# Token shift ahead of the feed-forward: a transfer within SBUF in place of two TensorE products

### What does this kernel compute?

```python
def shift_token(t):
    t1, t2 = jnp.split(t, 2, axis=-1)
    t2 = jnp.pad(t2, ((0, 0), (1, 0), (0, 0)))[:, :-1]
    return jnp.concatenate([t1, t2], axis=-1)

def _layer(x, wqkv, qs, ksc, wo, lg, lb, w1, b1, w2, b2):
    ...
    x = x + o @ wo
    h = shift_token(x)
    mu = h.mean(-1, keepdims=True)
    var = h.var(-1, keepdims=True)
    h = (h - mu) / jnp.sqrt(var + 1e-05) * lg + lb
    h = h @ w1 + b1
    a, g = jnp.split(h, 2, axis=-1)
    h = a * jax.nn.gelu(g, approximate=False)
    x = x + h @ w2 + b2
    return x
```

### What was edited?

The two products leave TensorE. `y1` becomes 3 x 64 columns wide for each sequence: VectorE writes the first half of the features to columns 0 to 63 and the second half to columns 128 to 191, and a transfer started by SyncE copies the second half of rows 0 to 126 to columns 64 to 127 of rows 1 to 127, for the two sequences of a pair. Row 0 of those columns is set to zero once. The moments become a step `hm` of their own, apart from `hs`, which is the transfer alone. Moments and normalisation read SBUF and not PSUM. The bank of `hs` is no longer there. The sum behind the first layer's feed-forward, one VectorE operation of 256 columns, becomes two of 128. The whole list `ORDER` is another one (only three of its lines are shown on each side).

```diff
+DHALF = D // 2
...
-PARTS = {"attn": "norm yT pq pk pv ss rot tq tk scores sm nm pT o wo", "ff": "hs xn hT gu down", "pre": "vprime agg rounding",
+PARTS = {"attn": "norm yT pq pk pv ss rot tq tk scores sm nm pT o wo", "ff": "hs hm xn hT gu down", "pre": "vprime agg rounding",
...
-    quant.2 hT.3.1.0 hs.3.1.1 gu.3.1.0.0 xn.3.1.1 gu.3.1.0.1 gu.3.1.0.2 dT.2 hc.2.0 hc.2.1 hT.3.1.1 hc.2.2 hc.2.3
-    gu.3.1.1.0 gu.3.1.1.1 gu.3.1.1.2 h.2.0 h.2.1 hq.2.0 hqT.2.0 hq.2.1 down.3.1.0 hqT.2.1 h.2.2 h.2.3 hq.2.2 hqT.2.2
-    hq.2.3 down.3.1.1 hqT.2.3 ffn.2 vs.3 ks.3 qs.3 z_moments.3 zn.3 zT.3 qc.3 kc.3 s1.3 s2.3 p1.3 p2.3 vc.3 p1T.3
+    o.3.7 wo.3.6 wo.3.7 quant.2 hT.3.1.0 hm.3.1.1 gu.3.1.0.0 hs.3.1.1 gu.3.1.0.1 xn.3.1.1 gu.3.1.0.2 dT.2 hc.2.0
+    hT.3.1.1 hc.2.1 hc.2.2 hc.2.3 gu.3.1.1.0 gu.3.1.1.1 gu.3.1.1.2 down.3.1.0 h.2.0 h.2.1 hq.2.0 hqT.2.0 hq.2.1
+    down.3.1.1 hqT.2.1 h.2.2 h.2.3 hq.2.2 hqT.2.2 hq.2.3 hqT.2.3 ffn.2 vs.3 ks.3 qs.3 z_moments.3 zn.3 zT.3 qc.3
...
-    if name == "hs":
-        return ("xn", *unit[1:])
...
-        y1 = sb("y1", [128, LAYERS, NB, 128])
+        y1 = sb("y1", [128, LAYERS, NB, 3 * DHALF])
...
+            def shift_tokens(g, l, pair):
+
+                a, b = 2 * pair, 2 * pair + 2
+                banks.wait_for(sp, g, read=[("wo", NB * l + n) for n in range(a, b)])
+                if g:
+                    hn_ready.wait(sp, g - 1, PAIRS * l + pair + 1)
+                shifted_in[l, pair].raised_by(sp.dma_start(y1[1:T, l, a:b, DHALF:D], y1[0:T - 1, l, a:b, D:D + DHALF]))
...
+            pool.memset(y1[0:1, :, :, DHALF:D], 0.0)
...
-                "hs": feed_forward_deviations,
+                "hm": feed_forward_deviations,
...
+            def unshifted(l, b):
+                return y1[:, l, b, :].rearrange("p (c d) -> p c d", c=3)[:, 0:3:2, :]
...
-                ins = dve.tensor_tensor(y1[:, l, b, :], u, y0[:, g % 2, b, :], ALU.add)
+                ins = dve.tensor_tensor(unshifted(l, b), u.rearrange("p (c d) -> p c d", c=2),
+                                        y0[:, g % 2, b, :].rearrange("p (c d) -> p c d", c=2), ALU.add)
...
-                return lambda b: banks.of(g, ("hs", l, pair))[:, (b % 2) * 128:(b % 2) * 128 + 128]
+                return lambda b: y1[:, l, 2 * pair + b % 2, 0:D]
...
-                banks.wait_filled(dve, g, ("hs", l, pair))
+                shifted_in[l, pair].wait(dve, g, 1)
...
-                banks.frees(g, ("hs", l, pair), normalise(g, PAIRS * l + pair + 1, shifted(g, l, pair), xn, hmeanvar,
-                                                          hrstd, hrstd_ready, range(a, a + 2)))
+                if FF_AT[(g, l, pair)] >= 2:
+                    before, *step = steps_of("hs")[FF_AT[(g, l, pair)] - 2]
+                    banks.wait_filled(dve, before, ("hT", *step))
+                hn_ready.raised_by(normalise(g, PAIRS * l + pair + 1, shifted(g, l, pair), xn, hmeanvar,
+                                             hrstd, hrstd_ready, range(a, a + 2)))
...
-                dst, src = (y0[:, g % 2, :, :], y1[:, l, :, :]) if l < LAYERS - 1 else (x2[:, :, :], xs[:, g % 2, :, :])
-                ins = dve.tensor_tensor(dst[:, a:b, :].rearrange("p b d -> p (b d)"), banks.of(g, name)[:, 0:256],
-                                        src[:, a:b, :].rearrange("p b d -> p (b d)"), ALU.add)
+                u = banks.of(g, name)[:, 0:256]
+                if l < LAYERS - 1:
+                    for n in range(2):
+                        ins = dve.tensor_tensor(
+                            y0[:, g % 2, a + n, :].rearrange("p (c d) -> p c d", c=2),
+                            u[:, n * 128:n * 128 + 128].rearrange("p (c d) -> p c d", c=2), unshifted(l, a + n), ALU.add)
+                else:
+                    ins = dve.tensor_tensor(x2[:, a:b, :].rearrange("p b d -> p (b d)"), u,
+                                            xs[:, g % 2, a:b, :].rearrange("p b d -> p (b d)"), ALU.add)
...
-            def shift_tokens(g, l, pair):
-
-
-                banks.wait_for(pe, g, read=[("wo", NB * l + 2 * pair + n) for n in range(2)])
-                banks.wait_for(pe, g, ("hs", l, pair))
-                u = banks.of(g, ("hs", l, pair))[:, 0:256].rearrange("p (b d) -> p b d", b=2)
-                at = CONST_COLS["ident"][0]
-                for n, eye in enumerate((ident, cst[:, at - 1:at + 127])):
-                    d = slice(64 * n, 64 * n + 64)
-                    ins = pe.matmul(u[:, :, d], eye, y1[:, l, 2 * pair:2 * pair + 2, d], start=True, stop=True)
-                banks.fills(g, ("hs", l, pair), ins)
-
             def hidden_in(g, l, pair):
                 a = 2 * (FF_AT[(g, l, pair)] % 2)
-                turn(g, banks, ("hT", l, pair), [xn[:, b, :] for b in range(a, a + 2)], read=[("hs", l, pair)])
+                hn_ready.wait(pe, g, PAIRS * l + pair + 1)
+                turn(g, banks, ("hT", l, pair), [xn[:, b, :] for b in range(a, a + 2)])
```

More of the change, by code:

```diff
@@ L150 @@
 ORDER = """
[L151 to L205, removed]
@@ L206 @@
-    rot.3.5.1 scores.3.4 sm.3.4.0 ss.3.6.0 o.2.7 tq.3.5 hqT.1.0 hq.1.1 wo.2.6 wo.2.7 hqT.1.1 h.1.2 tk.3.5 rot.3.6.0
-    hs.2.1.1 pk.3.6 h.1.3 pv.3.6 sm.3.4.1 ss.3.6.1 hq.1.2 tq.3.6 xn.2.1.1 scores.3.5 pk.3.7 pv.3.7 pq.3.7 hT.2.1.1
-    nm.3.4.0 hqT.1.2 hq.1.3 hqT.1.3 ss.3.7.0 rot.3.6.1 gu.2.1.1.0 nm.3.4.1 gu.2.1.1.1 gu.2.1.1.2 sm.3.5.0 ss.3.7.1
-    ffn.1 pT.3.4.0 down.2.1.1 vs.2 ks.2 tk.3.6 pT.3.4.1 qs.2 z_moments.2 sm.3.5.1 scores.3.6 zn.2 zT.2 nm.3.5.0
-    o.3.4 qc.2 rot.3.7.0 kc.2 sm.3.6.0 rot.3.7.1 s1.2 s2.2 nm.3.5.1 wo.3.4 pT.3.5.0 tq.3.7 p1.2 tk.3.7 p2.2 pT.3.5.1
@@ L211 @@
-    vc.2 p1T.2 sm.3.6.1 scores.3.7 sm.3.7.0 o.3.5 nm.3.6.0 nm.3.6.1 c2s.2 nm.3.7.0 a.2 pT.3.6.0 wo.3.5 s2c.2
-    sm.3.7.1 nm.3.7.1 pT.3.6.1 hs.3.1.0 g.2 o.3.6 pT.3.7.0 mix.2 xn.3.1.0 pT.3.7.1 mixT.2 o.3.7 wo.3.6 wo.3.7
-    quant.2 hT.3.1.0 hs.3.1.1 gu.3.1.0.0 xn.3.1.1 gu.3.1.0.1 gu.3.1.0.2 dT.2 hc.2.0 hc.2.1 hT.3.1.1 hc.2.2 hc.2.3
-    gu.3.1.1.0 gu.3.1.1.1 gu.3.1.1.2 h.2.0 h.2.1 hq.2.0 hqT.2.0 hq.2.1 down.3.1.0 hqT.2.1 h.2.2 h.2.3 hq.2.2 hqT.2.2
-    hq.2.3 down.3.1.1 hqT.2.3 ffn.2 vs.3 ks.3 qs.3 z_moments.3 zn.3 zT.3 qc.3 kc.3 s1.3 s2.3 p1.3 p2.3 vc.3 p1T.3
@@ L216 @@
-    c2s.3 a.3 s2c.3 g.3 mix.3 mixT.3 quant.3 dT.3 hc.3.0 hc.3.1 hc.3.2 hc.3.3 h.3.0 h.3.1 hq.3.0 hqT.3.0 hq.3.1
-    hqT.3.1 h.3.2 h.3.3 hq.3.2 hqT.3.2 hq.3.3 hqT.3.3 ffn.3
+    vprime.0 agg.0 norm.0.0 norm.0.1 vprime.1 yT.0.0.0 pq.0.0 ss.0.0.0 agg.1 hs.0.0.0 pv.0.0 yT.0.0.1 pk.0.0
+    ss.0.0.1 pq.0.1 ss.0.1.0 norm.1.0 rot.0.0.0 pq.0.2 pv.0.1 rot.0.0.1 yT.1.0.0 pk.0.1 pk.0.2 tq.0.0 pv.0.2 pq.0.3
+    tk.0.0 scores.0.0 rot.0.1.0 ss.0.1.1 tq.0.1 rot.0.1.1 sm.0.0.0 tk.0.1 ss.0.2.0 pv.0.3 sm.0.0.1 ss.0.2.1 nm.0.0.0
@@ new lines @@
+    scores.0.1 rot.0.2.0 sm.0.1.0 vprime.2 pT.0.0.0 nm.0.0.1 pq.1.0 pk.0.3 rot.0.2.1 nm.0.1.0 pT.0.0.1 sm.0.1.1
+    tq.0.2 ss.0.3.0 tk.0.2 o.0.0 nm.0.1.1 ss.0.3.1 rot.0.3.0 pT.0.1.0 ss.1.0.0 scores.0.2 hs.0.0.1 pT.0.1.1 pq.1.1
+    sm.0.2.0 rot.0.3.1 o.0.1 sm.0.2.1 pk.1.0 wo.0.0 nm.0.2.0 wo.0.1 pk.1.1 nm.0.2.1 tq.0.3 pT.0.2.0 rot.1.0.0 pv.1.0
+    pT.0.2.1 hm.0.0.0 pv.1.1 ss.1.0.1 xn.0.0.0 rot.1.0.1 o.0.2 ss.1.1.0 norm.1.1 hT.0.0.0 tq.1.0 tk.0.3 gu.0.0.0.0
+    ss.1.1.1 gu.0.0.0.1 gu.0.0.0.2 scores.0.3 sm.0.3.0 tk.1.0 sm.0.3.1 down.0.0.0 nm.0.3.0 wo.0.2 yT.0.1.0
@@ new lines @@
+    scores.1.0 rot.1.1.0 nm.0.3.1 pq.0.4 hs.1.0.0 pk.0.4 pT.0.3.0 pT.0.3.1 sm.1.0.0 pq.0.5 rot.1.1.1 tq.1.1 o.0.3
+    tk.1.1 sm.1.0.1 ss.0.4.0 rot.0.4.0 pv.0.4 nm.1.0.0 ss.0.4.1 wo.0.3 rot.0.4.1 scores.1.1 nm.1.0.1 pk.0.5 sm.1.1.0
+    tk.0.4 hm.0.0.1 tq.0.4 pT.1.0.0 magnitudes.0 hT.0.0.1 xn.0.0.1 sm.1.1.1 nm.1.1.0 ss.0.5.0 rot.0.5.0 pT.1.0.1
+    gu.0.0.1.0 gu.0.0.1.1 gu.0.0.1.2 o.1.0 scores.0.4 nm.1.1.1 ss.0.5.1 sm.0.4.0 down.0.0.1 rot.0.5.1 wo.1.0
+    yT.0.1.1 pT.1.1.0 yT.1.0.1 nm.0.4.0 agg.2 pT.1.1.1 pq.1.2 o.1.1 pq.1.3 sm.0.4.1 ss.1.2.0 wo.1.1 tk.0.5 tq.0.5
@@ new lines @@
+    pk.1.2 rot.1.2.0 nm.0.4.1 pv.0.5 pT.0.4.0 hm.1.0.0 scores.0.5 ss.1.2.1 hs.0.1.0 sm.0.5.0 xn.1.0.0 ss.1.3.0
+    pv.1.2 rounding.0 pk.1.3 pT.0.4.1 hs.1.0.1 pv.1.3 ss.1.3.1 hT.1.0.0 tq.1.2 o.0.4 rot.1.2.1 gu.1.0.0.0 hs.0.1.1
+    nm.0.5.0 gu.1.0.0.1 rot.1.3.0 gu.1.0.0.2 pq.0.6 tk.1.2 sm.0.5.1 rot.1.3.1 vprime.3 nm.0.5.1 scores.1.2
+    down.1.0.0 ss.0.6.0 pk.0.6 pk.0.7 tk.1.3 pT.0.5.0 pv.0.6 pT.0.5.1 sm.1.2.0 ss.0.6.1 pq.0.7 rot.0.6.0 o.0.5
+    rot.0.6.1 tq.1.3 sm.1.2.1 yT.1.1.0 nm.1.2.0 wo.0.4 wo.0.5 scores.1.3 ss.0.7.0 pT.1.2.0 tk.0.6 tq.0.6 nm.1.2.1
@@ new lines @@
+    pv.0.7 yT.2.0.0 hs.2.0.0 pT.1.2.1 sm.1.3.0 norm.2.0 sm.1.3.1 ss.0.7.1 scores.0.6 rot.0.7.0 sm.0.6.0 pq.2.0 o.1.2
+    nm.1.3.0 rot.0.7.1 pk.2.0 tq.0.7 hm.0.1.0 pT.1.3.0 pv.2.0 nm.1.3.1 tk.0.7 nm.0.6.0 taps.0 ss.2.0.0 vs.0 sm.0.6.1
+    pq.2.1 ss.2.0.1 pk.2.1 xn.0.1.0 pT.1.3.1 rot.2.0.0 pq.1.4 scores.0.7 rot.2.0.1 o.1.3 sm.0.7.0 nm.0.6.1 wo.1.2
+    sm.0.7.1 ss.2.1.0 ss.2.1.1 pk.1.4 nm.0.7.0 wo.1.3 pT.0.6.0 ks.0 rot.2.1.0 nm.0.7.1 hm.1.0.1 pT.0.6.1 pv.2.1
```

(11 more changed lines are left out.)

45 lines of the change are left out of this document (40 added, 5 removed).

### Where does the old version spend its time?

How to read it: one execution, slowest core, us unless ns; L and a number is a source line. 1 busy time by engine, 2 the same in 40 slices (tenths; PEclk the granted TensorE clock), 3 DMA queues, 4 the chain that set the end, 5 groups by cost and what they waited for, 6 DMA issues and landing times.

```text
span 563.5 us, 10211 instructions
## 1 busy us (share of the span) xinstructions
PE 481.0 (85%) x3348; PEld 355.2 (63%) x3348; DVE 449.8 (80%) x1250; ACT 376.4 (67%) x1037; POOL 277.3 (49%) x246
## 2 busy tenths in 40 slices
...
GB/s 236 260 1 62 70 2 2 1 8 5 31 1 2 2 1 2 2 1 11 2 1 1 2 20 0 3 12 1 2 1 19 2 13 0 1 19 0 2 0 19
...
## 3 DMA queue, kind: packets, MB, share of 16 engines
...
## 4 chain that ended last, share of the span: by engine, by line
PE 65%; DVE 20%; ACT 6%; issue 4%; DMA 2%; SPq 1%; POOL 1%; POOLq 0%; DVEq 0%
PE bank L1363 21%; PE bank L1355 13%; PE bank L1372 10%; PE bank L1419 5%; PE bank L1437 5%; PE bank L1468 5%; PE bank L1415 2%; DMA scales<-in_rows_dram 1%; DVE ssq L946 1%; SPq L603 1%; DVE nmax L979 1%; DVE zn L904 1%; DVE t_cos L965 1%; DVE amax L1114 1%; DVE t_sin L968 1%
## 5 line engine op out<-in xcount | busy, mean ns | idle before, releaser
L709 POOL TENSOR_TENSOR rnorm<-ssqc,minus_half 128x8 f32<-128x8 f32 x64 | 105.0, 1645 | 30.8 <-DVE ssqc L951 30.6
L1363 PE MATMUL bank<-late_weights,yT 128*128 128x512 f32 x192 | 99.4, 616 | 2.2 <-ACT yT L1168 2.0
L1195 ACT ACTIVATE prob<-bank,nmax 128x128 f32<-128x128 f32 x256 | 91.0, 381 | 8.6 <-DVE nmax L979 8.5
L720 POOL TENSOR_TENSOR qk<-t_cos,rnorm 128x512 f32<-128x512 f32 x64 | 66.7, 1042 | 49.5 <-issue 31.3
L730 POOL TENSOR_TENSOR prob<-prob,rinv 128x512 f32<-128x512 f32 x64 | 67.5, 1060 | 31.6 <-DVE rinv L987 31.6
L1195 ACT ACTIVATION_READ_ACCUMULATOR prob<-bank,nmax 128x1 f32 x256 | 56.4, 220 | 0.0
L1180 ACT ACTIVATE sq<-bank 128x512 f32<-128x512 f32 x64 | 38.9, 615 | 14.8 <-PE bank L1363 14.3
L979 DVE TENSOR_REDUCE nmax<-bank 128x4 f32<-128x512 f32 x64 | 43.2, 679 | 6.6 <-PE bank L1419 6.3
L946 DVE TENSOR_REDUCE ssq<-sq 128x8 f32<-128x512 f32 x64 | 43.1, 674 | 5.5 <-ACT sq L1180 5.4
L973 DVE TENSOR_TENSOR t_cos<-t_cos,t_sin 128x512 f32<-128x512 f32 x64 | 45.2, 707 | 2.2
L1468 PE MATMUL bank<-zT,w1g 128*128 128x256 f32 (+1 forms) x192 | 45.6, 380 | 0.0
(11 more groups left out here) (205 smaller groups left out, 1057.4 us busy)
## 6 DMA issues: line engine op xcount, KB each, us to landing
...
x<-in_x_dram SPq DMA_DIRECT2D x4, 256.0 KB, 3.1
out_dram<-x SPq DMA_DIRECT2D x4, 256.0 KB, 2.3
...
```

What stands on the lines that cost most here:

```text
L709: rnorm_ready.raised_by(pool.tensor_tensor(rnorm[:, p, heads], ssqc[:, p, heads], minus_half[:, 0:HEADS], ALU.pow))
L720: qk_ready.raised_by(pool.tensor_tensor(qk[:, p, part, :].rearrange("p (h d) -> p h d", h=HEADS), t_cos[:, p, part, :].rearrange("p (h d) ...
L1195: ins = act.activation(prob[:, p, s, h, :], banks.of(g, ("sim", i, s))[:, h * 128:h * 128 + 128], ACT.Exp, bias=nmax[:, p, HALF * s + h:HA ...
L1363: ins = pe.matmul(bk.of(g, name)[0:rows, 0:cols], lhsT, rhs, start=(n == 0), stop=(n == len(pairs) - 1))
```

### How fast was the old version?

| what | value |
|---|---|
| median of 3 runs | 561.89 us (561.7 to 563.53) |
| the profiled execution's own time, and its span | 565.32 us, 563.5 us |
| TensorE busy (matmul), instructions | 481.0 us (85%), 3348 |
| VectorE busy | 449.8 us (80%), 1250 |
| ScalarE busy | 376.4 us (67%), 1037 |
| GpSimd busy | 277.3 us (49%), 246 |
| chain that ended last, by engine | TensorE 65%, VectorE 20%, ScalarE 6%, issue 4%, DMA 2% |
| mean granted TensorE clock | 0.926 |

### What did the forecast say?

The prediction took TensorE to bound the kernel between about 100 and 465 us: 561.9 - 8 (shift's matmuls) - 0.5 (freed bank) + 1.5 (late landings) = about 555 us, range 549 to 560.5 us.

### What happened to the run time?

New time over old: 1.052, so slower.

The changed kernel takes 591.68 us (median of 4 runs, 589.4 to 593.31) against 561.95 us of the kernel before in the same comparison: a ratio of 1.052, 95% interval 1.0473 to 1.0567. It is 30 us slower. The profiled execution has a span of 588.3 us.

The account below looks back on a forecast made before the run.

Parts of the forecast that it names:

- The transfers' latency: For the shift's 16 transfers in 256-byte pieces: each perhaps 2.3 to 3 us from issue to landing.
- Its cover by the list: In the full stretches, steps between a pair's last attention product and its moments cover the transfer; late landings cost 1.5 us.
- The way to a slower kernel that the prediction named: Transfers take 4 to 5 us, VectorE stands 0.8 us before 16 moments, 566 us; slower by over 0.3%: chance 0.08.
- What leaves TensorE leaves the time: Between about 100 and 465 us, removing the shift's matmuls, 10.0 us busy, takes 8 us off the time.
- The change in VectorE's own work near zero: On VectorE, normalisation from SBUF saves a few tens of ns for 32, split sums add about 1 us; together near zero.
- The tail behind 465 us keeps its length: At the end, quantisation work stands between the last transfer and its moments, so the tail's length stays unchanged.
- The bank that comes free: The bank held from shift to normalisation serves other products, filling some of TensorE's last gaps, perhaps 0.5 us gained.

### Why was the prediction wrong?

The forecast was 555 us (549 to 560.5), a gain of 7 us; the kernel takes 591.68 us, 1.052 of the time before. The main cause: each of the 16 transfers of shifted halves covers 127 rows, and its packets pass one behind another, as on one of the 16 DMA engines (a share of 0.08, 3.7 us from the first packet to the last), so it lands 5.4 us after its issue, and VectorE, which works in order, stands 34.1 us for them. With the same rows moved as two transfers, of 112 and of 15 rows, the kernel took 565.6 us (1.0039 of the time before, interval 0.9995 to 1.0084); with no transfer at all, 560.6 us (0.9956). The transfers cost 32 us in the changed kernel's list of steps and 28 us in the list of the kernel before (1.0551 with them, 1.0046 without), so the list is not the cause. (With the shift's products kept on TensorE the changed kernel's list took 578.8 and 583.4 us, by where the products stood; it is slow with products in it, and not without.) A part of the transfers' cost can come by way of TensorE's clock, and was not measured apart: the granted clock of the three full stretches (100 to 400 us) fell from 1.00 to 0.95, 0.98 and 0.98 while TensorE's gaps there grew from 5.1 to 23.4 us, and without transfers in the same list it was 1.00.

- **The transfers' latency: this step failed.** The prediction took 2.3 to 3 us from issue to landing, from stores and loads of 256 KB. Those cover all 128 rows, and the store keeps 0.83 of the 16 DMA engines busy. The 63.5 KB of the shift kept 0.08 of them busy for 3.7 us. Measured: 5.3 to 5.6 us. Cut into 112 and 15 rows, each part landed in 2.0 us, so the estimate fits a transfer whose packets pass side by side (up to 19 at once) and not this one.
- **Its cover by the list: this step failed with it.** By the prediction the steps between a pair's attention output and its moments cover the transfers, but for 1.5 us. At the first transfer VectorE has 2.2 us of other work and then stands 3.5 us; over the kernel it stands 13 times, 2.6 us in the mean: 34.1 us in place of 1.5.
- **The way to a slower kernel that the prediction named had the right mechanism and too small a size.** It said 4 to 5 us a transfer, 0.8 us of standing before each of 16 moments, and 566 us. The transfer took 5.4 us and VectorE's stand was 2.6 us a time. The chance given to any slower kernel was 0.08.
- **What leaves TensorE leaves the time: this step failed as well.** The prediction took 8 us off the time for the shift's products, from 10.0 us of busy matmuls in stretches in which TensorE was 97 to 99% busy. Without the products, without transfers and with no step moved, the kernel took 565.5 us, 1.0046 of the time before (interval 1.0008 to 1.0085). TensorE's total busy time fell by 5.1 us and not by 10.0 (some matmul records are missing there, so the true fall is no larger), and its gaps in the three full stretches grew by up to 6.1 us. Even in the new list, without transfers, the gain is 0.4%. What sets the pace from 100 to 465 us in place of TensorE alone stays open: VectorE is 90 to 95% busy there, each step hands over to the next engine, and the bank that the shift no longer takes changes the banks of later products; none of these was tried apart.
- **The change in VectorE's own work near zero: right.** Its busy time went from 449.8 to 448.6 us. The normalisation got 11 ns shorter in the mean (401 to 390 ns) and not a few tens, which no row of before gave, and the sums that were split in two cost 0.4 us more, not 1 us.
- **The tail behind 465 us keeps its length: not longer.** Before, 99.0 us pass from the last attention sum that feeds a shift (464.5 us) to the end; after, 95.9 us (from 492.4 us). The quantisation work did not cover the last transfer whole, though: VectorE stood 1.2 us for it. Why the tail is 3.1 us shorter is not shown.
- **The bank that comes free, a gain of 0.5 us: not seen.** In the old list, without products and transfers, TensorE had more gaps, not fewer.

Of the 37 us between forecast and result, the time from issue to landing is the larger part. With two transfers of 2.0 us each in place of one of 5.4 us the kernel took 565.6 us, 26 us less. The other 10 us are the gain on TensorE that did not come, and VectorE's waits of 8.4 us that remained; how the two share them is not shown. Even with landings as quick as assumed there was no gain.
